# Four-layer residual stack: recurrent products of the LSTM as one fp32 matmul per gate, and the low half of the odd carry of the row convolution on VectorE

**Trace summary.** How to read it: one execution, slowest core, us unless ns; L and a number is a source line. 1 busy time by engine, 2 the same in 40 slices (tenths; PEclk the granted TensorE clock), 3 DMA queues, 4 the chain that set the end, 5 groups by cost and what they waited for, 6 DMA issues and landing times. The chain is left out here.

```text
span 2902.3 us, 54834 instructions
## 1 busy us (share of the span) xinstructions
PE 2289.7 (79%) x18324; PEld 1595.6 (55%) x18324; DVE 2192.7 (76%) x4132; ACT 1715.9 (59%) x3213; POOL 1188.0 (41%) x1148
## 2 busy tenths in 40 slices
PE   4888877677736766763988888888885999999998
PEld 2444333232324444441776777766774777777776
DVE  7888878566624778876899999999997666666666
ACT  4887877555657766752676666666663333333333
POOL 5586774000033423335422333233321555555555
PEclk9999999799968889885999999999998999999999
DMA  8787744899933756647232233332333323222221
GB/s 296 224 252 217 221 133 123 307 375 357 354 105 103 258 185 220 232 147 247 102 131 106 111 130 130 130 109 110 128 116 114 108 94 108 94 105 98 101 102 51
DMA packets 286230, 481.28 MB, mean 166 GB/s; under 512 B 16434, under 2 KB 150082, under 8 KB 273858
## 3 DMA queue, kind: packets, MB, share of 16 engines
q1 hardware_dynamic: 152626, 412.72, 40.3%
q10 hardware_dynamic: 133520, 67.51, 8.0%
HBM read 292.34 MB, written 168.95 MB: 159 GB/s over the span
## 5 line engine op out<-in xcount | busy, mean ns | idle before, releaser
L1739 POOL TENSOR_TENSOR lstm_xl<-lstm_xn,lstm_xh 128x512 f16<-128x512 f32 x128 | 154.0, 1204 | 503.3 <-ACT lstm_xh L1628 503.3
L1618 ACT ACTIVATE lstm_z<-lstm_z,lstm_bias 128x256 f32<-128x256 f32 x768 | 320.1, 441 | 8.4 <-PE lstm_z L1570 8.4
L1570 PE MATMUL lstm_z<-lstm_hh,lstm_wh 128*128 128x256 f16 x1024 | 240.8, 276 | 104.0 <-DVE lstm_hh L1702 94.5
L569 PE MATMUL dw_gate<-dw_xe,dw_v 128*64 128x512 f16 x768 | 211.0, 413 | 107.0 <-DVE dw_xo L742 49.6
L1564 PE MATMUL lstm_z<-lstm_xh,lstm_wh 128*128 128x256 f16 x1024 | 279.7, 273 | 13.7 <-POOL lstm_xl L1739 13.7
L1564 PE MATMUL lstm_z<-lstm_xl,lstm_wh 128*128 128x256 f16 x1024 | 279.7, 273 | 0.0
L1564 PE MATMUL lstm_z<-lstm_xh,lstm_wl 128*128 128x256 f16 x1024 | 279.7, 273 | 0.0
L1073 POOL TENSOR_TENSOR tri_xl<-tri_xn,tri_xh 128x512 f32 x128 | 156.7, 1224 | 273.8 <-ACT tri_xn L1215 273.7
L1644 ACT ACTIVATE lstm_tanh_c<-lstm_cell_gate 128x256 f32<-128x256 f32 x256 | 106.7, 417 | 255.0 <-DVE lstm_cell_gate L1671 254.8
L1570 PE MATMUL lstm_z<-lstm_hh,lstm_wl 128*128 128x256 f16 x1024 | 238.2, 273 | 0.0
L569 PE MATMUL dw_gate<-dw_xo,dw_v 128*64 128x512 f16 x768 | 211.3, 414 | 0.0
(11 more groups left out here) (293 smaller groups left out, 7818.0 us busy)
## 6 DMA issues: line engine op xcount, KB each, us to landing
dw_xq<-in_x_quads_dram SPq DMA_DIRECT2D x32, 1152.0 KB, 7.6
hf<-dw_bt ACTq DMA_DIRECT2D x64, 512.0 KB, 3.9
mix_hin<-hf SPq DMA_DIRECT2D x64, 512.0 KB, 6.0
mix_xin<-in_x_mix_dram SPq DMA_DIRECT2D x64, 512.0 KB, 7.1
tri_xin<-x SPq DMA_DIRECT2D x64, 512.0 KB, 3.4
tri_xr<-x SPq DMA_DIRECT2D x64, 512.0 KB, 4.2
x<-tri_xo SPq DMA_DIRECT2D x64, 512.0 KB, 3.2
lstm_xin<-x SPq DMA_DIRECT2D x32, 1024.0 KB, 8.8
```

The source lines that it names most:

```text
L569: last = nc.tensor.matmul(ps[u][half, :], v[:, s, wt, u, dc, kern, :], tile[:, s, hl, u, :, :, dc:dc + SK].rearrange("p b r k -> p (b r) k ...
L1570: return nc.tensor.matmul(z[q][r % 2][:, g * N:(g + 1) * N], a[:, GATES + GATE_W[g], :], b[:, q, :], start=False, stop=True, skip_group_ch ...
L1618: return nc.scalar.activation(out, z[q][s][:, g * N:(g + 1) * N], fn, bias=bc[:, GATE_W[g]:GATE_W[g] + 1], scale=DESCALE)
L1739: nc.gpsimd.tensor_tensor(xl[:, k, b, :], xn[:, b, :], xh[:, k, b, :], ALU.subtract).then_inc(xl_done, 1)
```

**Old kernel.**

| what | before |
|---|---|
| median of 3 runs | 2898.95 us (2893.39 to 2904.58) |
| profiled execution, its own time | 2904.02 us |
| its span | 2902.3 us |
| PE busy in the span | 2289.7 us (79%) |
| VectorE busy in the span | 2192.7 us (76%) |
| LSTM: `hh` and `hl` on VectorE, one half-step | 0.42 us and 0.42 us |
| row convolution: `even_conv` copy on ScalarE | 2602.81 us, for 0.36 us |
| row convolution: `even_sum` on VectorE, which reads it | starts at 2603.61 us |

**Reference program.**

```python
# layer 2, a step (xw_t = x_t @ Wx + bias)
z = xw_t + h @ Wm
zi, zf, zo, zg = jnp.split(z, 4, axis=-1)
i = jax.nn.sigmoid(zi)
f = jax.nn.sigmoid(zf)
o = jax.nn.sigmoid(zo)
g = jnp.tanh(zg)
c_new = f * c + i * g
h_new = o * jnp.tanh(c_new)
...
# layer 3, a step
new = row + jax.nn.relu(conv1d_same(carry, W))
```

**Change tried.** In the LSTM the state is kept as an fp32 tensor `hs` in SBUF, and the recurrent weights as fp32 `wr`. `h_part` has 4 fp32 matmuls in place of 12 fp16 ones. The two VectorE instructions that formed `hh` and `hl` are gone, and the waits follow. In the row convolution `rc_odd_lo` is formed on VectorE right after `rc_odd_hi`, and ahead of the row's output `fin`; GpSimd no longer forms it.

```diff
 def h_part(t, r, q, wait=True):
-    def product(g, a, b):
-        return nc.tensor.matmul(z[q][r % 2][:, g * N:(g + 1) * N], a[:, GATES + GATE_W[g], :], b[:, q, :],
+    def product(g):
+        return nc.tensor.matmul(z[q][r % 2][:, g * N:(g + 1) * N], wr[:, GATE_W[g], :], hs[:, q, :],
                                 start=False, stop=True, skip_group_check=True)
     if wait:
-        pe.wait_ge(hh_done[q], t)
-    for g in (FORGET, IN, CELL, OUT):
-        product(g, wh, hh)
-        product(g, wl, hh)
-    if wait:
-        pe.wait_ge(h_ready[q], t)
-    product(FORGET, wh, hl)
-    product(IN, wh, hl).then_inc(z_first[q], 1)
-    product(CELL, wh, hl)
-    last = product(OUT, wh, hl)
-    last.then_inc(z_second[q], 1)
+        pe.wait_ge(h_done[q], t)
+    product(FORGET)
+    product(IN).then_inc(z_first[q], 1)
+    product(CELL)
+    product(OUT).then_inc(z_second[q], 1)
...
 # LSTM, VectorE
-nc.vector.tensor_tensor(state(q, s), state(q, s), tc[:, q, :],
+nc.vector.tensor_tensor(hs[:, q, :], z[q][s][:, OUT * N:(OUT + 1) * N], tc[:, q, :],
                         ALU.mult).then_inc(h_done[q], 1)
-dve.wait_ge(h_done[q], t + 1)
-nc.vector.tensor_scalar(hh[:, q, :], state(q, s), SA, None,
-                        ALU.mult).then_inc(hh_done[q], 1)
-dve.wait_ge(hh_done[q], t + 1)
-nc.vector.scalar_tensor_tensor(hl[:, q, :], state(q, s), SA, hh[:, q, :],
-                               ALU.mult, ALU.subtract).then_inc(h_ready[q], 1)
...
 # row convolution, VectorE
 nc.vector.tensor_scalar(inner(oh), new[:, s, :, :, 1], 1.0, None, ALU.mult).then_inc(odd_hi, 1)
+dve.wait_ge(odd_hi, t + 1)
+nc.vector.tensor_tensor(inner(ol), new[:, s, :, :, 1], inner(oh), ALU.subtract).then_inc(odd_lo, 1)
...
 # row convolution, GpSimd
-pool.wait_ge(odd_hi, t + 1)
-nc.gpsimd.tensor_tensor(inner(ol), new[:, s, :, :, 1], inner(oh),
-                        ALU.subtract).then_inc(odd_lo, 1)
```

More of the change, by code:

```diff
@@ L1461, in stage_lstm @@
         w32 = n.sb("w32", [C, 2 * GATES, C])
-        wh = n.sb("wh", [C, 2 * GATES, C], F16)
-        wl = n.sb("wl", [C, 2 * GATES, C], F16)
+        wh = n.sb("wh", [C, GATES, C], F16)
+        wl = n.sb("wl", [C, GATES, C], F16)
+        wr = n.sb("wr", [C, GATES, C])
         bc = n.sb("bias", [C, GATES])
@@ L1468, in stage_lstm @@
         xl = n.sb("xl", [C, 2, B, TILE], F16)
-        hh = n.sb("hh", [C, 2, N], F16)
-        hl = n.sb("hl", [C, 2, N], F16)
+        hs = n.sb("hs", [C, 2, N])
         cg = n.sb("cell_gate", [C, 2, 2, N])
@@ L1494, in _ @@
             def _(dve):
-                nc.vector.memset(hh[:, :, :], 0.0)
-                nc.vector.memset(hl[:, :, :], 0.0)
+                nc.vector.memset(hs[:, :, :], 0.0)
                 nc.vector.memset(cg[:, :, 0, :], 0.0)
                 dve.wait_ge(w_in, 16 * 3 * GATES)
-                split_weights(nc, dve, w_hi, 1, w32[:, :, :], wh[:, :, :], wl[:, :, :]).then_inc(setup, 1)
+                nc.vector.tensor_scalar(wr[:, :, :], w32[:, GATES:2 * GATES, :], SA * SW, None, ALU.mult)
+                split_weights(nc, dve, w_hi, 1, w32[:, 0:GATES, :], wh[:, :, :], wl[:, :, :]).then_inc(setup, 1)
         z = [[n.ps(f"z{q}{s}", [C, GATES * N]) for s in range(2)] for q in range(2)]
@@ L1513, in stage_lstm @@
         h_done = [n.sem(f"h_done{q}") for q in range(2)]
-        hh_done = [n.sem(f"hh_done{q}") for q in range(2)]
-        h_ready = [n.sem(f"h_ready{q}") for q in range(2)]
         x3_rows = n.sem("x3_rows")
@@ L1593, in tile @@
                                 if not (first and r < 2):
-                                    pe.wait_ge(x3_rows, t * 2 - 2)
+                                    pe.wait_ge(h_done[1], t - 1)
                                 x_part(k, r, 1)
@@ L1597, in tile @@
                                 if not (first and r == 0):
-                                    pe.wait_ge(x3_rows, t * 2 - 1)
+                                    pe.wait_ge(h_done[0], t)
                                 x_part(k, r + 1, 0)
                             elif not last:
-                                pe.wait_ge(x3_rows, t * 2 - 1)
+                                pe.wait_ge(h_done[0], t)
                                 pe.wait_ge(xl_done, i * (2 * B) + (k + 2) * B)
@@ L1672, in new_cell @@
                                             ALU.add).then_inc(c_ready[q], 1)
-                def state(q, s):
-                    return z[q][s][:, OUT * N:(OUT + 1) * N]
                 def residual(i, k, r, q, reused):
@@ L1683, in residual @@
                     cols = slice(q * N, (q + 1) * N)
-                    nc.vector.tensor_tensor(xout[:, k, r, cols], state(q, r % 2), xres[:, k, r, cols],
+                    nc.vector.tensor_tensor(xout[:, k, r, cols], hs[:, q, :], xres[:, k, r, cols],
                                             ALU.add).then_inc(x3_rows, 1)
@@ L1711, in tile @@
                                 new_cell(t + q, 1 - q)
+                            dve.wait_ge(h_done[q], t + 1)
                             residual(i, k, r, q, reused)
```

**Predicted.** TensorE was to bound the LSTM, and the chain over pair and ScalarE the row convolution; 28 us and 56 us made 84 us less, about 2816 us. The stated prediction was 2818 us, range 2785 to 2876.

**Effect.** New time over old: 0.9674, so faster.

The changed kernel takes 2804.05 us (median of 4 runs, 2800.69 to 2815.08), against 2901.76 us of the kernel before (4 runs). The ratio is 0.9674, with a 95% interval of 0.9646 to 0.9702: about 98 us less. The profiled execution has a span of 2799.0 us, where that of before had 2902.3 us. The prediction of 2818 us, with 2785 to 2876 as its range, holds it.

The account below looks back on a forecast made before the run.

Parts of the forecast that it names:

- VectorE limits the LSTM and TensorE becomes the limit: LSTM: VectorE, busy 94.41 of 100 us, stops being the limit; TensorE takes over at 3.12 us per half-step.
- VectorE's load: LSTM: without two instructions of 0.42 us each, VectorE needs about 3.05 - 0.84 = 2.2 us per half-step.
- The way from one state of a half to the next: LSTM: the recurrence itself takes some 4.8 us and fits into two half-steps.
- An fp32 product of 256 columns costs 0.43 us: LSTM: estimated from 0.86 us of TensorE for an fp32 product of 512 columns.
- The LSTM's term: LSTM: each of 256 half-steps goes from 3.23 to 3.12 us, 28 us less.
- first fp32 weight load: LSTM: it hides badly behind a short fp16 matmul, adding about 0.09 us to the 3.03 us half-step.
- The row convolution's term: Row convolution: 128 rows save 0.44 us each, from 5.19 to about 4.75 us, 56 us less.
- The new limit: Row convolution: the chain over pair, ScalarE's normalisation and the copy of the even sums binds at about 4.75 us.
- One step inside it: Row convolution: the odd low half takes VectorE about 0.42 us and is ready before the eight high matmuls end.
- The strongest way to a slower kernel: LSTM: fp32 weight loads don't hide; half-step 3.9 us, LSTM 170 us more, kernel about 3015 us; chance of slower 0.10.
- What the fp32 products cost: LSTM: TensorE gets more work; 12 x 0.109 + 4 x 0.43 = 3.03 us per half-step.

**Why the prediction was right.**

**The main cause.** The 98 us come from two limits that were lifted, each in its own stage. In the LSTM VectorE was the limit, and two of its instructions per half-step went away: 41.5 us. Putting the two back into the changed kernel, with nothing reading their results, made that stage 63 us longer, though VectorE's load was then a little above that of before (3.17 against 3.05 us per half-step). In the row convolution TensorE stood still in every row until the odd low half was ready, and now it is ready in time: 55.6 us. With the LSTM part alone the kernel took 2863.98 us (39 us less), with the row-convolution part alone 2849.52 us (53 us less), and the ratios multiply to 0.9677 against 0.9674 for both.

**VectorE limits the LSTM and TensorE becomes the limit** was forecast, and holds: VectorE fell from 94.41 to 71.09 us in 100, TensorE rose from 86.36 to 100.00. VectorE's load, forecast at 2.2 us per half-step, was 0.7109 x 3.03 = 2.15 us. The way from one state of a half to the next, forecast at about 4.8 us, fits into two half-steps of 3.04 us: between 1500 and 2000 us TensorE never waited for the state. With fp16 products and no conversions, at 2.73 us per half-step, it did, 126 times, so 4.8 us may be too short; what those waits come from is open.

**An fp32 product of 256 columns costs 0.43 us**: 1.73 us for four, as forecast from one of 512 columns in the mix stage.

**The LSTM's term was mis-sized: 28 us forecast, 41.5 us measured.** Two steps were off. The forecast added 0.09 us per half-step for a first fp32 weight load that shows behind a short fp16 matmul. It doesn't show: the last fp16 matmul starts at 1902.66, the load at 1902.67, and the first fp32 matmul at 1902.77, at the usual 0.11 us. So the half-step is 3.04 us and not 3.12, which is worth 256 x 0.08 = 20 us. Against it, the half-step before was read from one window as 3.23 us; over the whole stage it is 818.8 / 256 = 3.20 us, worth 8 us the other way. With 3.04 and 3.20 us the sum is 256 x 0.16 = 41 us.

**The row convolution's term was right: 56 us forecast, 55.6 us measured**, with 4.75 us per row. The new limit was forecast as the chain over `pair`, ScalarE's normalisation and its copy of the even result, and the waits agree. VectorE's even sum now waits for ScalarE's copy of the even result and no longer for TensorE, and TensorE waits about 0.15 us for the even high half. Waits after, between 2300 and 2800 us:
```profile
DVE rc_even_sum L1904 <- ACT rc_even_conv L1878: 59.0, 101, 0.6
...
PEld rc_conv_even L1845 <- ACT rc_even_hi L1881: 16.1, 68, 0.3
```
No run changed that chain by itself. But where `fin` was held back, and the even sum with it, the stage took 623.4 us and not 606.3.

**One step inside it missed:** the low half was to take VectorE 0.42 us, and it takes 0.71 us. It starts at 2604.05, while GpSimd's `pair` runs (2603.77 to 2604.49), and ends 0.27 us after that, which looks like a wait for `pair`; no run parted the two. There was room for it, since TensorE wants it only at 2605.14. The forecast also took GpSimd's 1.12 us as what the instruction costs there. With the low half left on GpSimd and `fin` held back on VectorE until it was done, the same instruction took 0.672 us and the stage 623.4 us instead of 661.9: the wait came from a collision of two engines, not from a slow one. With the low half formed on VectorE and GpSimd still doing its old work for nobody, the stage stayed at 606.8 us, so its relief counts for nothing.

**The strongest way to a slower kernel that was named** was that fp32 weight loads don't hide behind streams of 256 columns, 0.2 us for each product. Eight loads take 1.60 us and lie beside matmuls that hold TensorE for 1.73 us. It is close: 0.20 us of load (1.60 / 8) to 0.216 us of matmul (1.73 / 8) for each record. The Trainium skill, "TensorE: Matmul & The Clock Gate", section "Weight-path perf modes — Fast Weight Load (FWL) and DoubleRow", says that the fast weight load isn't used for fp32; the trace is in keeping with it, with 0.20 us for an fp32 load and 0.10 us for an fp16 one.

**What the fp32 products cost** was rightly seen as the price. With twelve fp16 products and no conversions, the low half of the state left out, the LSTM took 699.7 us: 119 us less than before, and the fp32 products give 78 us of it back. The 119 us hold VectorE's relief and the shorter way from the state to its first product. Written down before that run were 130 and 90 us.

**What to carry to other kernels.**

An operand split costs the engine that forms the halves as well as TensorE. Where that engine is the limit, a product with more TensorE time (1.73 us against 1.31 us per half-step here) can be the faster one; its worth ends where TensorE becomes the limit, so add up TensorE's whole time per step first. And where an instruction takes much longer than its like (1.12 us against 0.68 us for the even low half on the same engine), look at what the neighbour engine runs in that time before you move it: holding the neighbour's instruction back gave 38.5 of the 55.6 us.

**What the runs showed of the hardware that was not expected.**

VectorE and GpSimd held each other up in whole instructions. Timeline before, one row of the row convolution:
```profile
2601.03 0.72 POOL L1960 TENSOR_TENSOR rc_pair<-rc_new 128x256 f32<-128x256 f32 x1 [0.51 <-DVE rc_new L1934]
2601.19 1.10 DVE L1941 SCALAR_TENSOR_TENSOR rc_fin<-rc_new,rc_xin 128x512 f32<-128x512 f32 x1
```
`fin` ends at 2602.29, 0.54 us after `pair` ends at 2601.75, and GpSimd's low half (2601.71, 1.12 us) ends at 2602.83, 0.54 us after `fin`. Each looks as if it began its work when the other ended. In the changed kernel VectorE's low half ends 0.27 us after `pair`. All of them read two operands from SBUF. The Trainium skill, "SBUF — State Buffer", section "Who interferes with whom", says that a VectorE instruction with two SBUF inputs contends with a GpSimd instruction that reads SBUF, and that the pair of ports which they share is under an exclusive lock; the ends in the trace agree, and so does the 0.672 us once `fin` was held back.

The same shows in the LSTM, in the kernel before too. There the sum `cell_gate` reads two products from SBUF. It takes 0.425 us in the median and up to 1.416 us, the long ones while GpSimd works on `lstm_xl` or `lstm_xn`, parts of the LSTM's normalised input. Timeline before:
```profile
1899.76 1.16 POOL L1739 TENSOR_TENSOR lstm_xl<-lstm_xn,lstm_xh 128x512 f16<-128x512 f32 x1 [10.36 <-ACT lstm_xh L1628]
1899.78 1.41 DVE L1671 TENSOR_TENSOR lstm_cell_gate<-lstm_prod 128x256 f32<-128x256 f32 x1
```
Between 1500 and 2000 us its mean was 0.590 us, so about 0.17 us of VectorE's 3.05 us per half-step were such waiting, an estimate from the mean and the median. In the changed kernel that mean is 0.427 us. The residual, 0.41 to 0.42 us each time before, takes up to 0.83 us there, now that the state it reads lies in SBUF and not in PSUM. It has room; with the conversions back, and VectorE at its limit, its mean was 0.663 us. With fp16 products and no conversions neither is long: 0.457 us at most for `cell_gate` and 0.426 us for the residual.
